# Taking the probabilities' product transposed in the three attention stages of a Perceiver-like block

## The chip, the cores and the metric

The kernel runs on one core of one Trainium2 chip, in a single launch. The metric is the device time of one execution in microseconds (us); lower is better. The engines of the core are named as in the profile: PE is TensorE (matrix products), DVE is VectorE, ACT is ScalarE, POOL is GpSimd, SP is SyncE, which issues transfers.

## The reference, cut to what matters

Six residual blocks follow each other on x of shape (32, 32, 512), each on the LayerNorm of what came before. Four of them are attentions of 16 heads with head size 32; keys are masked causally.

```python
x = x + _L0_xattn_ref(_layernorm(x), ctx_512, Wq, Wkv_expand, Wout)   # stage x0
x = x + _L0_attn_ref(_layernorm(x), Wq, Wk, Wv, Wb, bb, Wo)           # stage a0
x = x + _L0_ffn_ref(_layernorm(x), gate, up, down and their scales)   # stage f0
x = x + _L1_xattn_ref(_layernorm(x), ctx_512, Wq, Wkv_expand, Wout)   # stage x1
x = x + _L1_attn_ref(_layernorm(x), qkv_w, qkv_b, out_w, out_b, alibi_slopes)  # stage a1
x = x + _L1_ffn_ref(_layernorm(x), weight, bias)                      # stage f1

# each attention:
scores = jnp.einsum('bhqd,bhkd->bhqk', qh, kh) * inv_sqrt_d           # masked; a1 adds a bias
attn = jax.nn.softmax(scores, axis=-1)
out = jnp.einsum('bhqk,bhkd->bhqd', attn, vh)                         # a0: vh replaced by a solved U
out = out.transpose(0, 2, 1, 3).reshape(b, sq, H)
return out @ Wout.T
```

In a0 the values are first replaced by the solution of a triangular system built from a softmax of keys with keys and a gate beta.

## The kernel before, in words

The 1024 tokens are 8 tiles of 128 tokens; a tile holds 4 sequences of 32 tokens. A running number g counts 48 pieces of work, 8 tiles in each of the six stages (x0 is g = 0 to 7, a0 8 to 15, f0 16 to 23, x1 24 to 31, a1 32 to 39, f1 40 to 47). Every engine runs its own program, an order written out by hand, slot after slot; semaphores alone tie them together. A slot of g holds the attention of tile g, and beside it the projections of g + 1, the LayerNorm transposes of g + 2, the statistics of g + 3 and the rest of g - 1. Large products are split into three passes of 128x512 (`mm3`: high with high, high with low, low with high part), so every activation is split into a high part, copied by ScalarE, and a low part, the difference, taken by VectorE.

Attention of a tile (`attend`, a0's tiles one slot late) consists of 64 products of 32x32: for each head h and sequence b, the transposed probabilities `pT` are the stationary operand, the values the moving one, and the output lies with tokens on partitions, in PSUM bank `B_O`. These products have the line of the helper `blocks` (L1113), as have the scores and the steps of a0's solve. VectorE then multiplies by the reciprocal of the row sums (`o_norm`, L806; the sums come from `sum_p`, L840 and L841, off the path of the product), TensorE transposes the result in four 128x128 products with the identity (`o_transpose`, L1173), ScalarE copies its high part (`split_o`, L480), VectorE its low part (L812), and `out_project` (L999 to L1003, with `o_hi`, `o_lo` and `wt`) multiplies by the output weight into bank `B_Y`. VectorE's `residual` (L787) ends the tile.

Two kinds of slot matter. `slot(g)` serves x0, x1 and a1: TensorE's order there is scores, q projection, output transposes of g - 1, k and v projections, LayerNorm transposes of g + 2 (`ln_transpose`, L1032), attention of g, output product of g - 1. In some of them VectorE also takes the low part of a weight (`prepare`, L663). `a0_slot(g)` serves a0: key products (`score_kk`, L1134), q projection, attention of g - 1, most of the k projection, then five solve steps with other work between. A solve step passes from TensorE (L1113) to VectorE (L866, L867) to ScalarE (`next_lk`, L523) and back. VectorE's `make_l` builds the system; `stats_next` (L679) takes the statistics of tile g + 3, GpSimd turns them into a scale (L389 to L395), ScalarE's `normalise` (L453) applies it, and ScalarE works through its queue in order:

```python
                if normalised_here(g):
                    normalise(g + 3)
                next_lk(g, 0)
                split_o(g - 1)
                next_lk(g, 1)
```

f0 begins with the gate products of the first two tiles (`gate_up`, L1300), whose input is split at L684, with attention and output product of tile 15 between them.

## Time and profile before

| what | value |
|---|---|
| median of 3 runs | 793.96 us |
| the 3 runs | 795.78, 793.96, 785.76 us |
| the profiled execution | 786.82 us |
| its span, first to last instruction | 784.9 us |
| PE busy | 705.9 us, 90% of the span |
| DVE busy | 550.9 us, 70% |
| ACT busy | 279.4 us, 36% |
| POOL busy | 101.6 us, 13% |
| mean granted TensorE clock | 0.967 |

The span ends 1.92 us short of the execution's time; that rest lies around it. A busy time is the union of an engine's instructions; matrix products are pipelined, so a busy PE is not PE at its peak. In a timeline, a row has start, duration, engine, line, operation, output and inputs with partitions and shape, the count of instructions merged, and in brackets the engine's idle time just before and what ended it; "issue" is idle time with nothing found that ended it. The spacing of two starts is what an instruction costs its engine; the duration also holds the tail that overlaps the next one.

### The profile page before, as it was taken

Reading aid. Unit: us, or ns where it says so; the run is one execution under the profiler, and the core shown is the slowest. Engines: PE = TensorE matmul, PEld = TensorE weight load, DVE = VectorE, ACT = ScalarE, POOL = GpSimd, SP = SyncE. Lnnn points to the kernel's source line nnn. Section 1 sums busy time; section 2 is a strip of 40 time slices with the busy share of each in tenths; the row PEclk is TensorE's granted clock in tenths of the full one; section 3 lists DMA queues with packets and bytes.
Section 4 is the critical chain, followed back from the end, with each engine's and each line's share of the span. In section 5 each row is a group of like instructions: output and inputs, shape, how many; then the busy total and the mean of one; then the engine's idle time right before and its main releaser. Section 6 shows DMA issues by size and latency. Waiting matters only on the chain.

```text
span 784.9 us, 33893 instructions
## 1 busy us (share of the span) xinstructions
PE 705.9 (90%) x15560; PEld 583.4 (74%) x15560; DVE 550.9 (70%) x1036; ACT 279.4 (36%) x499; POOL 101.6 (13%) x191
## 2 busy tenths in 40 slices
PE   1899998989999999878979999988999999999665
PEld 1688786667777777767969898967786888888544
DVE  3799855787878888775845454459995786776545
ACT  3444314533534434433834251444441121111121
POOL 3111121120110110200001010011110010001222
PEclk9999998999999999989989999999999999999788
DMA  8232100010101001101120030033200000000011
GB/s 289 98 103 85 51 7 2 7 58 4 58 4 57 4 8 53 58 3 58 55 81 1 1 121 1 1 112 102 79 7 3 4 3 3 3 2 3 2 39 68
DMA packets 16604, 33.29 MB, mean 42 GB/s; under 512 B 2000, under 2 KB 2128, under 8 KB 16464
## 3 DMA queue, kind: packets, MB, share of 16 engines
q1 hardware_dynamic: 15952, 30.10, 11.4%
q8 instruction: 122, 2.00, 1.1%
q0 software_dynamic: 512, 1.05, 0.7%
q14 instruction: 18, 0.15, 0.1%
HBM read 29.05 MB, written 2.10 MB: 40 GB/s over the span
## 4 chain that ended last, share of the span: by engine, by line
PE 78%; DVE 9%; issue 7%; ACT 3%; DMA 2%; POOL 1%; SPq 0%; DVEq 0%; ACTq 0%; POOLq 0%
PE ps L1113 16%; PE ps L999 13%; PE ps L1003 12%; PE ps L1001 11%; PE ps L1300 10%; PE ps L1332 6%; PE ps L1032 3%; PE ps L1134 2%; PE ps L1103 2%; PE ps L1173 1%; DMA raw<-x_wq 1%; DVE stats L679 1%; PE ps L1144 1%; DMA raw<-x_wo 1%; DVE row_max L699 1%
## 5 line engine op out<-in xcount | busy, mean ns | idle before, releaser
L999 PE MATMUL ps<-wt,a_hi 128*128 128x512 f32 x256 | 108.3, 423 | 9.1 <-DVE a_lo L684 9.0
L1001 PE MATMUL ps<-wt,a_hi 128*128 128x512 f32 x256 | 103.1, 403 | 1.2 <-issue 1.2
L1003 PE MATMUL ps<-wt,a_lo 128*128 128x512 f32 x256 | 103.6, 405 | 0.3 <-issue 0.3
L1113 PEld LDWEIGHTS ps<-solve 32*32 32x32 f32 x5120 | 70.9, 106 | 26.4 <-issue 18.9
L1113 PE MATMUL ps<-solve 32*32 32x64 f32 (+1 forms) x5120 | 78.5, 213 | 12.2 <-DVE solve L858 4.4
L389 POOL TENSOR_SCALAR norm<-mean_var 128x1 f32<-128x1 f32 x48 | 12.6, 263 | 593.9 <-DVE mean_var L680 593.6
L1300 PE MATMUL ps<-a_hi,wt 128*128 128x256 f32 x320 | 75.8, 281 | 1.8 <-issue 1.8
L1300 PE MATMUL ps<-a_lo,wt 128*128 128x256 f32 x320 | 75.5, 278 | 0.0
L472 ACT ACTIVATE ex<-sc 128x512 f32<-128x512 f32 x32 | 20.2, 632 | 154.3 <-DVE sc L700 154.3
L999 PEld LDWEIGHTS ps<-wt,a_hi 128*128 128x128 f32 x256 | 49.5, 194 | 22.4 <-issue 11.7
L453 ACT ACTIVATE xn<-xres,norm 128x512 f32<-128x512 f32 x48 | 39.1, 816 | 70.7 <-POOL norm L395 70.7
L1300 PEld LDWEIGHTS ps<-a_hi,wt 128*128 128x128 f32 x320 | 60.4, 189 | 2.1 <-issue 1.8
L1300 PEld LDWEIGHTS ps<-a_lo,wt 128*128 128x128 f32 x320 | 59.9, 187 | 0.2
L999 PE MATMUL ps<-wt,o_hi 128*128 128x512 f32 x128 | 57.4, 448 | 2.1 <-issue 2.1
L1003 PEld LDWEIGHTS ps<-wt,a_lo 128*128 128x128 f32 x256 | 49.3, 192 | 13.3 <-issue 1.9
L1001 PEld LDWEIGHTS ps<-wt,a_hi 128*128 128x128 f32 x256 | 49.3, 193 | 9.6
L1332 PE MATMUL ps<-wt 128*128 128x512 f32 x192 | 47.2, 407 | 7.8 <-issue 7.8
L1001 PE MATMUL ps<-wt,o_hi 128*128 128x512 f32 x128 | 53.4, 417 | 0.6 <-issue 0.6
L1003 PE MATMUL ps<-wt,o_lo 128*128 128x512 f32 x128 | 53.8, 421 | 0.0
L459 ACT ACTIVATE a_hi<-ps 128x512 fp32r<-128x512 f32 x48 | 28.0, 589 | 61.9 <-PE ps L1032 36.6
L1332 PEld LDWEIGHTS ps<-wt 128*128 128x128 f32 x192 | 37.6, 198 | 16.6 <-issue 8.6
L684 DVE TENSOR_TENSOR a_lo<-ps,a_hi 128x512 fp32r<-128x512 f32 x48 | 32.3, 678 | 22.0 <-ACT a_hi L459 21.8
(124 smaller groups left out, 1419.7 us busy)
## 6 DMA issues: line engine op xcount, KB each, us to landing
raw<-gate_w SPq DMA_DIRECT2D x3, 1024.0 KB, 5.3
raw<-up_w SPq DMA_DIRECT2D x3, 1024.0 KB, 6.0
raw<-down_w SPq DMA_DIRECT2D x3, 1024.0 KB, 5.7
raw<-a_wqkv SPq DMA_DIRECT2D x3, 1024.0 KB, 5.4
raw<-x_wq SPq DMA_DIRECT2D x2, 1024.0 KB, 6.7
raw<-x_wo SPq DMA_DIRECT2D x2, 1024.0 KB, 5.5
raw<-a_wo SPq DMA_DIRECT2D x2, 1024.0 KB, 5.2
out<-xres SPq DMA_DIRECT2D x8, 256.0 KB, 2.0
```

What stands on the lines that cost most here:

```text
L453: nc.scalar.activation(xn[:, g % 2, :], xres[:, g % TILES, :], ACT.Identity, scale=norm[:, g % 2, 1:2], bias=norm[:, g % 2, 2:3]).then_inc ...
L459: nc.scalar.activation(a_hi[:, g % 2, :, :], ps[:, ln_bank(g), :].rearrange("p (k t) -> p k t", k=KT), ACT.Copy).then_inc(a_hi_ready, 1)
L472: nc.scalar.activation(ex[:, 0, :], sc[:, 0, :], ACT.Exp).then_inc(exp_done, 1)
L684: nc.vector.tensor_tensor(a_lo[:, g % 2, :, :], ps[:, ln_bank(g), :].rearrange("p (k t) -> p k t", k=KT), a_hi[:, g % 2, :, :].bitcast(F32 ...
L999: nc.tensor.matmul(dst, hi(k), w_hi_of(k), start=(k == 0), stop=False)
L1001: nc.tensor.matmul(dst, hi(k), w_lo_of(k), start=False, stop=False)
L1003: last = nc.tensor.matmul(dst, lo(k), w_hi_of(k), start=False, stop=(k == nk - 1))
L1032: last = nc.tensor.transpose(ps[:, ln_bank(g), P * k:P * (k + 1)], xn[:, g % 2, P * k:P * (k + 1)], ident)
L1103: last = nc.tensor.matmul(ps[:, B_Q + g % 2, :], part[:, g % 2, k, :], weight(UNITS[UNIT["sign"]][2][0], k), start=(k == 0 and j == 0), st ...
L1113: last = nc.tensor.matmul(dst(h, rows), lhs(h, rows), rhs(h, rows), start=True, stop=True)
L1300: last = nc.tensor.matmul(ps[:, bank, CHUNK * P * half:CHUNK * P * (half + 1)], slot_mem(UNITS[unit][2][0])[:, col0:col0 + P], part[:, :, ...
L1332: last = nc.tensor.matmul(ps[:, B_S + i, :], fuse[:, j, m, P * i:P * (i + 1)], weight(UNITS[unit][2][0], m % 4), start=(m == 0 and j == 0) ...
```

## The change

The values become the stationary operand and the transposed probabilities the moving one, so the product comes out transposed: channels of a head on partitions, tokens along the row, as the output product needs it. The four transposes, their buffer `o_sb` and the semaphores `o_ready` and `o_T` are gone. A token is now in a column, so the division by the row sum can no longer be done per partition afterwards: `transpose_p` takes row sums and reciprocal and multiplies the probabilities by it before it transposes them.

The four sequences have their 32 rows of the array, the four heads of a quarter their 32 columns. `attend` goes through four turns; in turn t sequence b takes the head of quarter (b + t) mod 4. Even and odd sequences write to two PSUM banks, and from the third turn on TensorE waits until the turn two back has completed (`pv_turn`). The order of the banks is changed so that each pair of output banks is adjacent, and the splits read both with a permuted view (`o_out`, `o_chunks`). ScalarE and VectorE take the split of the last tile's output at the head of a slot (in a0 ahead of the first `next_lk` and of VectorE's first solve step), and in `slot` TensorE takes the output product of g - 1 ahead of the attention of g.

```diff
--- before.py
+++ after.py
@@ -155,7 +155,6 @@
         rden = sb("rden", [P, 2, NH])
         lrow = sb("lrow", [P, NH])
         pT = sb("pT", [P, H])
-        o_sb = sb("o_sb", [P, H])
         o_hi = sb("o_hi", [P, KT, P], F32R)
         o_lo = sb("o_lo", [P, KT, P], F32R)
         solve = sb("solve", [P, 3 * H])
@@ -169,7 +168,7 @@
             "p s n -> p (s n)").rearrange("p (a m t) -> p a m t", a=2, m=MT)
 
         ps = es.enter_context(nc.psum_tensor("ps", [P, 8, 512], F32))
-        B_T, B_Q, B_K, B_V, B_S, B_KK, B_O, B_Y = range(8)
+        B_Q, B_K, B_V, B_Y, B_S, B_KK, B_O, B_T = range(8)
         B_KKS, B_QKS = B_S, B_S + 1
         GU_BANKS = (B_Q, B_K, B_V, B_O)
 
@@ -198,8 +197,8 @@
         kk_shifted, shifted, kk_exp, exp_done = sem("kk_shifted"), sem("shifted"), sem("kk_exp"), sem("exp_done")
         u0_ready, lt_ready, solve_mm, u_next, lk_ready, u_done = (
             sem("u0_ready"), sem("lt_ready"), sem("solve_mm"), sem("u_next"), sem("lk_ready"), sem("u_done"))
-        p_ready, pv_mm, o_ready = sem("p_ready"), sem("pv_mm"), sem("o_ready")
-        o_T, o_hi_ready, o_lo_ready, y_mm = sem("o_T"), sem("o_hi_ready"), sem("o_lo_ready"), sem("y_mm")
+        p_ready, pv_turn, pv_mm = sem("p_ready"), sem("pv_turn"), sem("pv_mm")
+        o_hi_ready, o_lo_ready, y_mm = sem("o_hi_ready"), sem("o_lo_ready"), sem("y_mm")
         x_new = sem("x_new")
         gu_mm, silu_ready, fused, fuse_hi, fuse_ready, down_mm = (
             sem("gu_mm"), sem("silu_ready"), sem("fused"), sem("fuse_hi"), sem("fuse_ready"), sem("down_mm"))
@@ -238,9 +237,18 @@
 
             return is_attn(g) and kind(g) == "a0"
 
-        def o_bank(g):
-
-            return B_T if is_attn(g + 1) and kind(g + 1) == "a0" else B_KK
+        def o_banks(g):
+
+            return (B_O, B_T) if is_attn(g + 1) and kind(g + 1) == "a0" else (B_KK, B_O)
+
+        def o_out(g):
+
+            even, odd = o_banks(g)
+            return ps[:, even:odd + 1, 0:KT * P // 2].rearrange("p a (m i) -> p m a i", i=S)
+
+        def o_chunks(ap):
+
+            return ap.rearrange("p k (c a i) -> p (k c) a i", a=2, i=S)
 
         def ctx_index(g):
             return g if kind(g) == "x0" else TILES + g - stage_tiles("x1")[0]
@@ -474,11 +482,10 @@
             def split_o(g):
                 if is_attn(g):
                     a = attn_index(g)
-                    act.wait_ge(o_T, a + 1)
+                    act.wait_ge(pv_mm, a + 1)
                     if a:
                         act.wait_ge(y_mm, a)
-                    nc.scalar.activation(o_hi[:], ps[:, o_bank(g), :].rearrange("p (k t) -> p k t", k=KT),
-                                         ACT.Copy).then_inc(o_hi_ready, 1)
+                    nc.scalar.activation(o_chunks(o_hi[:]), o_out(g), ACT.Copy).then_inc(o_hi_ready, 1)
 
             def take_v(g):
                 if not is_attn(g) or kind(g) == "a1":
@@ -533,8 +540,8 @@
                 nc.scalar.activation(LU[:, :, S:2 * S], heads(v_sb[:, g % 2, :]), ACT.Copy).then_inc(u0_ready, 1)
                 if normalised_here(g):
                     normalise(g + 3)
+                split_o(g - 1)
                 next_lk(g, 0)
-                split_o(g - 1)
                 next_lk(g, 1)
                 quant_quarter(*BESIDE_SOLVE[quarter_at(g, 1)])
                 next_lk(g, 2)
@@ -549,9 +556,9 @@
                 if g != SIGN_AT:
                     for name in PREPARE_AT.get(g, ()):
                         prepare(name)
+                split_o(g - 1)
                 if is_attn(g):
                     exponentials(g)
-                split_o(g - 1)
                 if is_attn(g) and normalised_here(g):
                     normalise(g + 3)
                 take_v(g + 1)
@@ -796,21 +803,11 @@
                 if normalised_here(g):
                     ln_stats(g + 3)
 
-            def o_norm(g):
-
-                if is_attn(g):
-                    a = attn_index(g)
-                    dve.wait_ge(pv_mm, a + 1)
-                    if a:
-                        dve.wait_ge(o_T, a)
-                    nc.vector.tensor_tensor(heads(o_sb[:]), heads(ps[:, B_O, :]), per_head(rden[:, 0, :]),
-                                            ALU.mult).then_inc(o_ready, 1)
-
             def split_o(g):
                 if is_attn(g):
                     dve.wait_ge(o_hi_ready, attn_index(g) + 1)
-                    nc.vector.tensor_tensor(o_lo[:], ps[:, o_bank(g), :].rearrange("p (k t) -> p k t", k=KT),
-                                            o_hi[:].bitcast(F32), ALU.subtract).then_inc(o_lo_ready, 1)
+                    nc.vector.tensor_tensor(o_chunks(o_lo[:]), o_out(g), o_chunks(o_hi[:].bitcast(F32)),
+                                            ALU.subtract).then_inc(o_lo_ready, 1)
 
             def causal_shift(g):
                 dve.wait_ge(score_mm, attn_index(g) + 1)
@@ -831,14 +828,12 @@
 
                 a = attn_index(g)
                 dve.wait_ge(exp_done, a + 1)
+                step(nc.vector.tensor_reduce(den[:, 0, :], heads(ex[:, 0, :]), AX_X, ALU.add))
+                step(nc.vector.reciprocal(rden[:, 0, :], den[:, 0, :]))
+                step(nc.vector.tensor_tensor(heads(ex[:, 0, :]), heads(ex[:, 0, :]), per_head(rden[:, 0, :]), ALU.mult))
                 if a:
                     dve.wait_ge(pv_mm, a)
                 nc.vector.transpose(pT[:], ex[:, 0, :]).then_inc(p_ready, 1)
-
-            def sum_p():
-
-                step(nc.vector.tensor_reduce(den[:, 0, :], heads(ex[:, 0, :]), AX_X, ALU.add))
-                step(nc.vector.reciprocal(rden[:, 0, :], den[:, 0, :]))
 
             def make_l(g):
 
@@ -871,13 +866,10 @@
                 if g == BESIDE_SOLVE_FROM:
                     clip_quarter(0, *BESIDE_SOLVE[0])
                 make_l(g)
-                if attends_late(g - 1):
-                    sum_p()
-                o_norm(g - 1)
                 stats_next(g)
+                split_o(g - 1)
                 solve_step(g, 0)
                 rotate_q(g + 1)
-                split_o(g - 1)
                 solve_step(g, 1)
                 take_rest(g + 1)
                 quarter_beside_solve(g, 0)
@@ -894,16 +886,12 @@
             def slot(g):
                 if attends_late(g - 1):
                     residual(g - 2)
-                    sum_p()
-                o_norm(g - 1)
+                split_o(g - 1)
                 if is_attn(g):
                     alibi_shift(g) if kind(g) == "a1" else causal_shift(g)
                 stats_next(g)
                 if is_attn(g):
                     transpose_p(g)
-                split_o(g - 1)
-                if is_attn(g):
-                    sum_p()
                 for name in PREPARE_AT.get(g, ()):
                     prepare(name)
                 rotate_q(g + 1)
@@ -989,7 +977,7 @@
 
         @block.tensor
         def _(pe):
-            issued = {"ln_T": 0, "o_T in bank T": 0}
+            issued = {"ln_T": 0, "o in bank T": 0}
 
 
 
@@ -1017,8 +1005,8 @@
             def bank_T_free():
                 if issued["ln_T"]:
                     pe.wait_ge(a_ready, issued["ln_T"])
-                if issued["o_T in bank T"]:
-                    pe.wait_ge(o_lo_ready, issued["o_T in bank T"])
+                if issued["o in bank T"]:
+                    pe.wait_ge(o_lo_ready, issued["o in bank T"])
 
             def ln_transpose(g):
                 pe.wait_ge(xn_ready, g + 1)
@@ -1084,7 +1072,7 @@
                 if is_attn(g) and kind(g) == "a0":
                     a = attn_index(g)
                     pe.wait_ge(beta_w_ready, 1)
-                    pe.wait_ge(o_ready, a - 1)
+                    pe.wait_ge(o_lo_ready, a - 1)
                     yield from mm3(ps[:, B_O, 0:NH], lambda k: a_hi[:, g % 2, k, :], lambda k: a_lo[:, g % 2, k, :],
                                    lambda k: beta_w[:, 0, k, :], lambda k: beta_w[:, 1, k, :], KT, beta_mm)
 
@@ -1161,20 +1149,6 @@
                 if half:
                     last.then_inc(score_mm, 1)
 
-            def o_transpose(g):
-                if not is_attn(g):
-                    return
-                pe.wait_ge(o_ready, attn_index(g) + 1)
-                if o_bank(g) == B_T:
-                    bank_T_free()
-                else:
-                    pe.wait_ge(o_lo_ready, attn_index(g))
-                for k in range(KT):
-                    last = nc.tensor.transpose(ps[:, o_bank(g), P * k:P * (k + 1)], o_sb[:, P * k:P * (k + 1)], ident)
-                last.then_inc(o_T, 1)
-                if o_bank(g) == B_T:
-                    issued["o_T in bank T"] = attn_index(g) + 1
-
             def out_project(g):
                 if not is_attn(g):
                     return
@@ -1215,20 +1189,32 @@
                 a = attn_index(g)
                 pe.wait_ge(p_ready, a + 1)
                 if a:
-                    pe.wait_ge(o_ready, a)
+                    pe.wait_ge(o_lo_ready, a)
+                if B_T in o_banks(g):
+                    bank_T_free()
+                    issued["o in bank T"] = a + 1
                 if a == 2 * TILES:
                     pe.wait_ge(fused, MT * TILES // CHUNK)
                 if kind(g) == "a0":
                     pe.wait_ge(u_done, 2 * (a0_index(g) + 1))
-                    rhs = lambda h, r: LU[r, h, S:2 * S]
                 else:
                     pe.wait_ge(v_ready, a + 1)
-                    rhs = lambda h, r: v_sb[r, g % 2, S * h:S * (h + 1)]
                 if g + 1 in A0:
                     pe.wait_ge(beta_ready, a0_index(g + 1) + 1)
-                blocks(col(ps[:, B_O, :]), col(pT), rhs).then_inc(pv_mm, 1)
-
-
+
+                for turn in range(BPT):
+                    if turn >= 2:
+                        pe.wait_ge(pv_turn, (BPT - 1) * a + turn - 1)
+                    for m in range(KT):
+                        for b in range(BPT):
+                            c = (b + turn) % BPT
+                            h = BPT * m + c
+                            rows, cols = slice(S * b, S * (b + 1)), slice(S * h, S * (h + 1))
+                            values = LU[rows, h, S:2 * S] if kind(g) == "a0" else v_sb[rows, g % 2, cols]
+                            place = S * (m * BPT // 2 + b // 2)
+                            last = nc.tensor.matmul(ps[S * c:S * (c + 1), o_banks(g)[b % 2], place:place + S], values,
+                                                    pT[rows, cols], start=True, stop=True)
+                    last.then_inc(pv_mm if turn == BPT - 1 else pv_turn, 1)
 
             def a0_slot(g):
                 k, v, y = k_project(g + 1), v_project(g + 1), out_project(g - 1)
@@ -1238,7 +1224,6 @@
                     attend(g - 1)
                 issue(k, 8)
                 solve_step(g, 0)
-                o_transpose(g - 1)
                 issue(k)
                 solve_step(g, 1)
                 issue(y, 2)
@@ -1264,15 +1249,14 @@
                 issue(q_project(g + 1))
                 if attends_late(g - 1):
                     attend(g - 1)
-                o_transpose(g - 1)
                 issue(k_project(g + 1))
                 issue(v_project(g + 1))
                 issue(beta_project(g + 1))
                 if transposed_here(g):
                     ln_transpose(g + 2)
+                issue(out_project(g - 1))
                 if is_attn(g) and not attends_late(g):
                     attend(g)
-                issue(out_project(g - 1))
                 qk_transpose(g + 1)
                 sign_project(g)
 
@@ -1286,7 +1270,7 @@
                 elif n == 2:
                     pe.wait_ge(shifted, 2 * TILES)
                 elif n == 3:
-                    pe.wait_ge(o_ready, 2 * TILES)
+                    pe.wait_ge(o_lo_ready, 2 * TILES)
                 if n >= 4:
                     pe.wait_ge(fused, n - 3)
                 if m == 0:
@@ -1309,7 +1293,6 @@
             gate_up(0, 0)
             attend(2 * TILES - 1)
             gate_up(0, 1)
-            o_transpose(2 * TILES - 1)
             gate_up(0, 2)
             issue(out_project(2 * TILES - 1))
             for c in range(TILES // CHUNK):
```

## Rows read from the trace of the kernel before

**Rows 1.** Windows: us, busy PE, PEld, DVE, ACT, POOL, granted clock, DMA, GB/s
```profile
62.97:73.67 10.70, 10.70 (x301) 8.73 (x305) 10.49 (x17) 5.03 (x8) 1.83 (x5) 1.00 0.34 108
85.76:96.47 10.71, 10.71 (x300) 8.72 (x304) 8.44 (x16) 3.02 (x7) 1.05 (x3) 1.00 0.01 3
...
632.41:647.33 14.92, 14.92 (x319) 12.11 (x323) 11.80 (x20) 2.65 (x4) 1.05 (x3) 1.00 0.01 3
```

**Rows 2.** Timeline of TensorE in an a1 slot: start, us, line, operation
```profile
640.69 0.60 PE L1173 MATMUL ps<-cst,o_sb 128*128 128x128 f32 x4
...
641.04 0.48 PE L999 MATMUL ps<-wt,a_hi 128*128 128x512 f32 x1
...
641.36 0.40 PE L1001 MATMUL ps<-wt,a_hi 128*128 128x512 f32 x1
641.60 0.40 PE L1003 MATMUL ps<-wt,a_lo 128*128 128x512 f32 x1
...
646.73 0.60 PE L1032 MATMUL ps<-cst,xn 128*128 128x128 f32 x4
...
647.26 1.29 PE L1113 MATMUL ps<-v_sb,pT 32*32 32x32 f32 x128
...
648.48 0.50 PE L999 MATMUL ps<-wt,o_hi 128*128 128x512 f32 x1
```

**Rows 3.** Timelines: first scores of x0, and VectorE in an a1 slot
```profile
25.30 1.29 PE L1113 MATMUL ps<-kT,qT 32*32 32x32 f32 x128 [1.72 <-DVE kT L748]
...
637.27 0.68 DVE L806 TENSOR_TENSOR o_sb<-ps,rden 128x512 f32<-128x512 f32 x1
...
643.27 0.25 DVE L841 RECIPROCAL rden<-den 128x16 f32<-128x16 f32 x1
643.56 0.69 DVE L729 TENSOR_TENSOR q_sb<-ps,solve 128x512 f32<-128x512 f32 x1
```

**Rows 4.** Timelines of two steady a0 slots, all engines
```profile
277.33 0.69 DVE L697 SCALAR_TENSOR_TENSOR sc<-ps,cst 128x512 f32<-128x512 f32 x1 [1.35 <-PE ps L1134]
...
312.79 0.65 DVE L840 TENSOR_REDUCE den<-ex 128x16 f32<-128x512 f32 x1
...
314.37 0.68 DVE L679 BATCH_NORM_STATS2 stats<-xres 128x6 f32<-128x512 f32 x1
...
316.63 0.81 ACT L453 ACTIVATE xn<-xres,norm 128x512 f32<-128x512 f32 x1 [4.50 <-POOL norm L395]
...
317.36 0.64 ACT L523 ACTIVATE solve<-ps 128x256 f32<-128x256 f32 x2
317.77 1.99 PE L1113 MATMUL ps<-solve 32*32 32x64 f32 x128 [0.87 <-ACT solve L523]
317.88 0.59 ACT L480 ACTIVATE o_hi<-ps 128x512 fp32r<-128x512 f32 x1
...
319.12 0.44 DVE L866 STREAM_TRANSPOSE solve<-ps 128x256 f32<-128x256 f32 x1
...
319.90 0.39 ACT L523 ACTIVATE solve<-ps 128x256 f32<-128x256 f32 x1 [1.42 <-DVE solve L867]
```

**Rows 5.** Timeline where a0 ends and f0 begins
```profile
362.38 0.65 DVE L684 TENSOR_TENSOR a_lo<-ps,a_hi 128x512 fp32r<-128x512 f32 x1
...
363.14 0.36 PE L1300 MATMUL ps<-a_hi,wt 128*128 128x256 f32 x1 [1.77 <-issue]
```

**Rows 6.** Timeline of TensorE where a1 ends and f1 begins
```profile
726.12 1.29 PE L1113 MATMUL ps<-kT,qT 32*32 32x32 f32 x128
...
731.78 1.93 PE L1113 MATMUL ps<-v_sb,pT 32*32 32x32 f32 x128 [2.38 <-DVE pT L836]
...
742.83 0.77 PE L999 MATMUL ps<-wt,o_hi 128*128 128x512 f32 x1 [0.61 <-issue]
...
747.99 0.39 PE L1103 MATMUL ps<-late_slot,a_hi 128*128 128x512 f32 x1
```

**Rows 7.** A window at the end of a1 (columns as in rows 1)
```profile
731.50:736.50 5.00, 4.72 (x135) 4.08 (x136) 2.33 (x5) 1.30 (x2) 2.06 (x3) 0.50 0.02 3
```

## The prediction

> **What bounds the kernel now.** I read the page first, then the windows of single slots (a slot is the work of one tile), then the timelines inside them. On the page TensorE is by far the busiest engine, with VectorE second (the table above). This average mixes three kinds of slot, and the windows separate them [rows 1]. In an a1 slot TensorE is busy for 14.92 of 14.92 us and VectorE for 11.80: TensorE alone sets the pace. A late x0 slot is alike (10.71 of 10.71, VectorE 8.44). But an x0 slot in which VectorE also splits a weight has VectorE busy for 10.49 of 10.70 us: there both are full, and what TensorE saves VectorE keeps. The third kind is the a0 slot. The reader should follow there the chain from VectorE's row sums to the second solve step: TensorE idles 0.87 us ahead of that step, waiting for ScalarE's copy, which itself stood behind the normalisation of a later tile, which waited for GpSimd [rows 4]. At the end of a1 the timeline shows TensorE waiting 2.38 and later 0.61 us [rows 6].
>
> **The a1 slot, and others bound by TensorE.** From the output's transposes to the first product after them 0.35 us pass, 640.69 to 641.04 [rows 2]. That product then runs 0.32 us until the next one, where the spacing inside a product run is 0.23: 0.09 more. Attention's 64 small products start 0.53 us after the four LayerNorm transposes, 646.73 to 647.26, 0.18 more than the 0.35 that four transposes take by themselves. In the new order the output product follows the LayerNorm transposes, attention follows it, and the next tile's scores follow attention with no large product between; the entry of 0.18 falls away. So a slot loses 0.35 + 0.09 + 0.18 = 0.62 us. Attention itself takes 1.22 us (647.26 to 648.48), 19 ns a product; four neighbours still use four different row and column groups, so I leave that as it is.
>
> Is VectorE then late? From the start of the scores, with 1.4 us for them and the split of the last tile's output, three softmax steps of 0.7, the statistics 0.9, then row sums, reciprocal (643.27 to 643.56) and the new multiplication, 0.7 + 0.3 + 0.7 [rows 3], and the transpose 0.7, the probabilities are ready after about 6.8 us; TensorE asks for them after 13, so the six microseconds of other products between hide the three operations. If that cover were gone, a slot would lose the 1.7 us. Thirteen slots are of this kind: three at the end of x0, ten from the sixth x1 tile to the seventh a1 tile: 13 x 0.62 = 8.1 us. In one of them the product of ones also waits for a residual, which now comes 1.2 us sooner: 0.8. Together **-8.9**.
>
> **The turns.** The two new waits inside attention stop TensorE until a turn that lies two back has completed. Nothing in the trace of before waits for TensorE on TensorE. Lower bound: a turn of 16 products is 0.30 us and its end shows 0.07 us after the next start (the block's 1.29 against 1.22), so the first turn is over at 0.37, and the third would begin at 0.61: 0. Upper bound: each wait empties the pipe, twice the 0.35 us that four transposes cost, 0.7 a slot. The block's short tail is the nearer row; I take 0.1 a slot in the thirteen: **+1.3**. Behind the wait stands the rest of attention and the next tile's scores.
>
> The Trainium skill, "TensorE: Matmul & The Clock Gate", section "The cost: per-tile semaphore tail", gives 126 ns measured for a group of 16 with one increment at its end. By that, an estimate, a turn's signal is out at 0.30 + 0.13 = 0.43, ahead of the third turn, and the sum would carry 0 in place of 1.3; no row here shows such a signal.
>
> **Slots that VectorE fills.** In x0's tiles 1 to 4 and x1's first five, the normalising of the output (0.68) goes and the multiplication of the probabilities comes (0.69, by an operation of the same kind and size) [rows 3]: 0. Their TensorE savings become idle time ahead of the scores. The first tile of x0 and of x1 has no earlier output whose normalising falls away, and its scores already wait for VectorE, 1.72 us in x0 [rows 3]: the multiplication adds 0.7 twice, **+1.4**.
>
> **The a0 slots.** Two things happen.
> First, three operations (1.7 us) go ahead of the probabilities' transpose at the end of the slot, and after it stand the split of the next input and a weight quarter, then the shift of the next key product. VectorE idles 1.35 us ahead of that shift [rows 4], so 1.7 - 1.35 = 0.35 us of delay is left.
> Second, the order after VectorE has made L. Before, row sums start at 312.79, statistics at 314.37, the solve step after it. Now statistics start at 312.79, but the output's split is queued ahead of the solve step, and ScalarE's half of that split stands behind the normalisation, which waits for GpSimd. From [rows 4]: statistics to normalisation 316.63 - 314.37 = 2.26; normalisation to the next ScalarE work 317.36 - 316.63 = 0.73; split on ScalarE to the end of VectorE's 319.12 - 317.88 = 1.24; VectorE's solve step to ScalarE's copy 319.90 - 319.12 = 0.78; copy to TensorE 317.77 - 317.36 = 0.41. Sum 5.42, so the second solve step starts at 318.21 instead of 317.77: 0.44 later. Nothing that follows on TensorE has slack to give it back, and what the removed transposes save falls into the idle time ahead of that step. Per slot 0.79; the first a0 slot has no row sums to lose and pays 1.0; in two slots TensorE itself stopped inside the first solve step and hides most. 5 x 0.79 + 0.4 + 0 + 1.0 = **+5.3** (from 0, if the order costs nothing, to 7 x 0.79 + 1.0 = 6.5).
>
> **Entry of f0.** The first gate product starts 0.11 us after the split of its input ends (362.38 + 0.65 to 363.14) [rows 5]. That split stands behind the probabilities' transpose: +1.7; between there and the last output product the transposes fall out: -0.44. The stage's first half waits for that product: **+1.3** (0 to 1.7).
>
> **The end of a1.** Here the new order pays most. Before, attention of the last tile started at 731.78, behind it came the output product of the tile before, then its residual, and VectorE's normalising of the last output stood behind that residual; the last output product ran from 742.83 to 747.99 [rows 6], that is 16.7 to 21.9 us after the last scores at 726.12. Now, counted from those scores: output product of the tile before at 1.8 to 4.7; probabilities at 6.7; attention to 8.0; ScalarE's split to 8.8; VectorE, after the input's split and the residual, to 9.6; last output product from 9.65, 2.9 us at 2.4 GHz or 5.1 at 1.2, as before. It ends at 12.5 to 14.8: 9.4 to 7.1 less. I take **-7.5**, near the end with the slow clock, since an idle stretch of 2 us remains and that of before was followed by it [rows 6, 7].
>
> **Sum.** -8.9 + 1.3 + 1.4 + 5.3 + 1.3 - 7.5 = -7.1 us. Against the profiled execution (span 784.9, 786.82 with what lies around it) that is 779.7. The four times of before lie at two levels, 785.76 and 786.82, 793.96 and 795.78, mean 790.6; I forecast 7.1 below that mean, rounded: **783 us**, 0.9% less. About 2% is what a measurement of this kernel can tell from no change.
>
> **Rivals.**
> *The clock falls in a0 (slower).* TensorE's idle time ahead of the second solve step grows from 0.87 by the 0.35 of the transposes and by 0.79 to 2.0 us. For it: the gap of 2.38 us at the end of a1 lies ahead of a window of 5.00 us at a granted 0.50, the lower level of 1.2 GHz [rows 6, 7]; against it: 0.87 us had no such result, and a0 is otherwise dense. Price: 5 us at half speed is 2.5 us of work per slot; in all eight slots +20, 803; in four, 793. [...] The Trainium skill, "TensorE: Matmul & The Clock Gate", section "What's actually happening", has the array run at 1.2 GHz after idling; the trace agrees (0.50). Chance 0.15.
> *a0 and f0 cost nothing*, because stops of TensorE fall elsewhere and hide the longer chain: 783 - 6.6 = 776. For it: two a0 slots already hide it. Against: the chain of [rows 4] is tight. Chance 0.17.
> *The turns empty the pipe*: 13 x 0.7 in place of 1.3, +7.8: 791. Against: the short tail of a block. Chance 0.1.
> *The change doesn't do what it says at the end*: the last output product still waits for a residual: +7.5, 790. Against: the order of VectorE's queue. Chance 0.08.
> The forecast has 0.5. Its own range is 776 to 790; with the rivals and the two levels of before, **771 to 799**. Faster by over 2% (below 778): most of the second case and a tenth of the forecast, 0.19. Slower by over 2% (above 810): the clock in every a0 slot and more, 0.06. Same 0.75.
>
> **What would show it.** Right: no product with the identity and the output; a1 slots of 14.3 us, fully busy; late x0 slots of 10.1; a0 gap ahead of the second solve step near 2 us, behind ScalarE's copy, at a granted 1.00; VectorE's split of the output waiting for ScalarE there; last output product 10 us after the last scores. Wrong: attention blocks well above 1.3 us (turns), TensorE waiting for VectorE in a1, half clock in a0, or a0 slots no longer than before.

## The result, and the profile after

After the change the median of 4 runs is 856.18 us (851.81 to 860.45); that of before, measured beside it, 793.47 (785.76 to 795.78). The ratio is 1.0808, 95% interval 1.0706 to 1.0911: slower by 8%, outside the range of the prediction. Ratios, here and below, compare the fast runs of both kernels alone, so they are not exactly the quotients of the medians. The profiled execution took 852.5 us with a span of 850.5.

The page after, first part and TensorE's clock in 40 slices:

```profile
span 850.5 us, 33562 instructions
...
PE 724.4 (85%) x15432; PEld 600.7 (71%) x15432; DVE 554.5 (65%) x1036; ACT 283.4 (33%) x499; POOL 110.6 (13%) x191
...
PEclk9897889799997998997989999999799999988989
```

TensorE has 128 products fewer than before (15,560 there) and is nevertheless busy 18.5 us longer, at a mean granted clock of 0.920 instead of 0.967; and it idles 126.1 us (850.5 - 724.4), before 79.0. So two things happened: it stands more, and it runs slower.

Where it stands, the groups of TensorE's instructions by line and shape show (busy us, mean ns of one | idle just before, and what ended it). `blocks` is now L1101, attention's products have a line of their own, L1215:

```profile
L1101 PE MATMUL ps<-solve 32*32 32x64 f32 x4096 | 77.2, 236 | 20.1 <-ACT solve L530 13.0 <-issue 5.1 <-DVE solve L853 1.9
...
L1101 PE MATMUL ps<-kT,qT 32*32 32x32 f32 x3072 | 38.4, 203 | 50.7 <-issue 43.9 <-DVE kT L755 6.7
L1215 PE MATMUL ps<-pT,v_sb 32*32 32x32 f32 x3072 | 32.1, 194 | 2.6 <-DVE pT L836 2.6
```

The same three groups of before:

```profile
L1113 PE MATMUL ps<-solve 32*32 32x64 f32 x4096 | 67.8, 218 | 11.7 <-DVE solve L858 4.4 <-issue 3.7 <-ACT solve L523 3.6
L1113 PE MATMUL ps<-kT,qT 32*32 32x32 f32 x3072 | 31.8, 194 | 9.9 <-DVE kT L748 5.8 <-issue 4.1
L1113 PE MATMUL ps<-v_sb,pT 32*32 32x32 f32 x3072 | 31.5, 195 | 2.4 <-DVE pT L836 2.4
```

The product that was changed costs what it did, 194 ns and 2.6 us of idle time for all of it: the turns cost nothing that counts. The loss lies ahead of and inside the *scores*, which the change does not touch: 43.9 us ended by "issue", that is by nothing that the trace shows, against 4.1. A second, smaller loss is ScalarE's copy in a0, 13.0 us against 3.6.

TensorE's timeline of two x1 tiles shows a tile without such a stop and one with it:

```profile
644.24 1.34 PE L1215 MATMUL ps<-pT,v_sb 32*32 32x32 f32 x128
645.50 3.70 PE L1327 MATMUL ps<-raw,ones 128*128 128x512 f32 x8
649.14 1.29 PE L1101 MATMUL ps<-kT,qT 32*32 32x32 f32 x128
...
657.98 1.34 PE L1215 MATMUL ps<-pT,v_sb 32*32 32x32 f32 x128
659.17 0.58 PE L1101 MATMUL ps<-kT,qT 32*32 32x32 f32 x44
661.88 0.92 PE L1101 MATMUL ps<-kT,qT 32*32 32x32 f32 x84 [2.13 <-issue]
```

In the first tile the product of ones lies between attention and scores; in the second they are neighbours, and TensorE stands 2.13 us in the middle of a block of equal products that wait for nothing, after 44 of 128 records. After 13 of the 18 stops inside the scores TensorE goes at half speed for a while, here after one of 1.66 us (large products start 0.42 us apart, 0.24 in [rows 2]):

```profile
695.85 0.77 PE L1101 MATMUL ps<-kT,qT 32*32 32x32 f32 x67 [1.66 <-issue]
...
697.22 0.63 PE L991 MATMUL ps<-wt,a_lo 128*128 128x512 f32 x1
697.64 0.63 PE L987 MATMUL ps<-wt,a_hi 128*128 128x512 f32 x1
```

The window behind it has a granted clock of 0.69, part of it at each of the two levels. After the five others the clock stays full, as in the second window, behind a stop of 1.88 us (columns as in [rows 1]):

```profile
696.50:702.00 5.50, 5.50 (x31) 4.33 (x19) 5.12 (x10) 1.25 (x2) 1.44 (x3) 0.69 0.02 6
729.25:733.00 3.75, 3.75 (x64) 3.12 (x65) 2.96 (x6) 0.63 (x1) 0.02 (x1) 1.00 0.02 4
```

The trace of before held the warning. Between the attention of x0's first tile and the scores of its second there is no output product, and there the same stop stands, in TensorE's timeline of *before*. The prediction rests on no row of this stretch:

```profile
31.35 1.29 PE L1113 MATMUL ps<-v_sb,pT 32*32 32x32 f32 x128
32.60 0.57 PE L1113 MATMUL ps<-kT,qT 32*32 32x32 f32 x43
35.36 0.92 PE L1113 MATMUL ps<-kT,qT 32*32 32x32 f32 x85 [2.19 <-issue]
```

The steady a0 slot, after, against [rows 4] (VectorE and ScalarE, then TensorE):

```profile
316.29 0.65 DVE L686 BATCH_NORM_STATS2 stats<-xres 128x6 f32<-128x512 f32 x1
...
318.52 0.82 ACT L461 ACTIVATE xn<-xres,norm 128x512 f32<-128x512 f32 x1 [3.09 <-POOL norm L403]
319.24 0.58 ACT L488 ACTIVATE o_hi<-ps 128x512 fp32r<-128x512 f32 x1
...
319.85 0.69 DVE L809 TENSOR_TENSOR o_lo<-ps,o_hi 128x512 fp32r<-128x512 f32 x1 [2.70 <-ACT o_hi L488]
...
321.24 0.38 ACT L530 ACTIVATE solve<-ps 128x256 f32<-128x256 f32 x1 [1.42 <-DVE solve L862]
...
321.68 3.52 PE L1101 MATMUL ps<-solve 32*32 32x64 f32 x128 [1.90 <-ACT solve L530]
```

The chain is the forecast one: the second solve step starts 321.68 - 316.29 = 5.39 us after the statistics, 5.42 were summed, and waits 1.90 us where 2.0 was expected. But the step then lasts 3.52 us where it took 1.99 before, and the window over it has a granted clock of 0.67:

```profile
321.68:326.68 5.00, 5.00 (x140) 4.82 (x140) 2.96 (x8) 1.15 (x3) 1.27 (x1) 0.67 0.01 3
```

TensorE at the entry of f0, against [rows 5], and at the end of a1, against [rows 6]:

```profile
405.92 0.36 PE L1284 MATMUL ps<-a_hi,wt 128*128 128x256 f32 x1 [3.50 <-issue]
...
797.80 1.14 PE L1101 MATMUL ps<-kT,qT 32*32 32x32 f32 x112
800.89 0.33 PE L1101 MATMUL ps<-kT,qT 32*32 32x32 f32 x16 [1.94 <-issue]
...
806.63 1.34 PE L1215 MATMUL ps<-pT,v_sb 32*32 32x32 f32 x128 [2.02 <-DVE pT L836]
...
810.03 0.77 PE L987 MATMUL ps<-wt,o_hi 128*128 128x512 f32 x1 [1.29 <-DVE o_lo L809]
```

### The profile page after: what moved, and what is told of

Read it like the earlier page. It is cut to its first block, busy times and chain, and to the rows that moved or that the text cites. A ratio compares the mean times of both kernels' runs of the same rounds, so it can differ in the third digit from the quotient of the medians.

```text
span 850.5 us, 33562 instructions
## 1 busy us (share of the span) xinstructions
PE 724.4 (85%) x15432; PEld 600.7 (71%) x15432; DVE 554.5 (65%) x1036; ACT 283.4 (33%) x499; POOL 110.6 (13%) x191
## 3 DMA queue, kind: packets, MB, share of 16 engines
q8 instruction: 121, 1.98, 1.0%
## 4 chain that ended last, share of the span: by engine, by line
PE 66%; DVE 15%; issue 12%; ACT 3%; POOL 2%; DMA 2%; SPq 0%; DVEq 0%; ACTq 0%; POOLq 0%
PE ps L1101 12%; PE ps L987 11%; PE ps L991 10%; PE ps L1284 10%; PE ps L989 9%; PE ps L1315 5%; PE ps L1215 3%; PE ps L1020 2%; PE ps L1122 1%; PE ps L1091 1%; DVE stats L686 1%; DVE row_max L706 1%; DVE sc L704 1%; DVE wt L670 1%; DMA raw<-x_wq 1%
## 5 line engine op out<-in xcount | busy, mean ns | idle before, releaser
L987 PE MATMUL ps<-wt,a_hi 128*128 128x512 f32 x256 | 117.2, 458 | 9.0 <-DVE a_lo L691 8.0
L991 PE MATMUL ps<-wt,a_lo 128*128 128x512 f32 x256 | 110.3, 431 | 2.0 <-issue 2.0
L989 PE MATMUL ps<-wt,a_hi 128*128 128x512 f32 x256 | 110.6, 432 | 0.0
L1101 PE MATMUL ps<-solve 32*32 32x64 f32 (+1 forms) x5120 | 88.1, 227 | 20.4 <-ACT solve L530 13.0
L1101 PEld LDWEIGHTS ps<-solve 32*32 32x32 f32 x5120 | 80.4, 116 | 35.1 <-issue 18.2
L397 POOL TENSOR_SCALAR norm<-mean_var 128x1 f32<-128x1 f32 x48 | 12.6, 263 | 626.8 <-DVE mean_var L687 626.5
L1101 PE MATMUL ps<-kT,qT 32*32 32x32 f32 x3072 | 38.4, 203 | 50.7 <-issue 43.9
L1101 PEld LDWEIGHTS ps<-kT,qT 32*32 32x32 f32 x3072 | 33.9, 114 | 54.7 <-issue 46.8
L987 PEld LDWEIGHTS ps<-wt,a_hi 128*128 128x128 f32 x256 | 54.5, 213 | 24.0 <-issue 11.2
L991 PEld LDWEIGHTS ps<-wt,a_lo 128*128 128x128 f32 x256 | 54.0, 211 | 15.5 <-issue 1.3
L989 PEld LDWEIGHTS ps<-wt,a_hi 128*128 128x128 f32 x256 | 54.9, 215 | 12.3 <-issue 1.0
```

Source lines behind the costliest of these rows:

```text
L397: nc.gpsimd.tensor_scalar(norm[:, b, 0:1], mean_var[:, b, 1:2], EPS, None, ALU.add).then_inc(pool_step, 1)
L987: nc.tensor.matmul(dst, hi(k), w_hi_of(k), start=(k == 0), stop=False)
L989: nc.tensor.matmul(dst, hi(k), w_lo_of(k), start=False, stop=False)
L991: last = nc.tensor.matmul(dst, lo(k), w_hi_of(k), start=False, stop=(k == nk - 1))
L1101: last = nc.tensor.matmul(dst(h, rows), lhs(h, rows), rhs(h, rows), start=True, stop=True)
```

## The experiments

**The theories.** *Supply:* TensorE's instructions run out. A block of 64 small products is 128 matmul and 128 weight-load records in 1.2 us; with two blocks next to each other 512 instructions go in 2.4 us, and the next ones have not been brought. Then the loss goes when large products lie between the blocks, in whichever kernel, and the half clock is its consequence. *Turns:* the new product, its waits or its two banks delay what follows. *VectorE:* the longer way to the probabilities delays the slots. *a0 order:* the a0 part of the loss comes from the split ahead of the first solve copy.

### The order put back (e1)

```diff
-                issue(out_project(g - 1))
                 if is_attn(g) and not attends_late(g):
                     attend(g)
+                issue(out_project(g - 1))
```

> The transposed product with its turns stays; only the order of two lines goes back, so that the 12 products of the output projection lie again between a tile's attention and the next tile's scores. Supply theory (TensorE stops for lack of instructions when two blocks of 64 small products follow each other, and the clock falls after the stop): the 43.9 us of idle time without a releaser at the scores fall below 8, the granted clock rises from 0.92 to 0.96 or more, and the time falls from 856 to between 785 and 800; the a0 loss of about 9 us stays. Turn theory (the waits between turns or the products off the diagonal of the array hold up what follows): the stops move to the output products behind attention, 840 to 855. VectorE theory (row sums and the multiplication ahead of the transpose now lie on the path): attention waits 1.7 us a slot for the probabilities, 830 to 850.

Measured: 802.03 us, ratio 1.0163 (1.0109 to 1.0217), 2 us above the range expected. Of the 63 us 51 (by the ratios, 0.0645 of 793) to 54 (by the medians) are gone with the transposed product and its turns still in place, so the turn theory falls. In the group of the scores "issue" falls from 43.9 to 5.9 us:

```profile
L1101 PE MATMUL ps<-kT,qT 32*32 32x32 f32 x3072 | 33.2, 198 | 11.8 <-DVE kT L755 5.9 <-issue 5.9
L1215 PE MATMUL ps<-pT,v_sb 32*32 32x32 f32 x3072 | 33.0, 197 | 12.6 <-DVE pT L836 10.3 <-issue 2.2
```

Both kernels have the same 15,432 matmul records. The span is 50.6 us shorter; TensorE's busy time falls by 24.5 us (724.4 to 699.9), its idle time by 26.1: TensorE idles 38.9 us less at the scores (50.7 to 11.8), and attention's new wait takes 10.0 of that back (2.6 to 12.6). So half of the loss was standing, the other half the same instructions at a lower clock. Two windows show what the transposed product does where the order is that of before, an a1 slot and an x0 slot in which VectorE splits a weight (columns as in [rows 1]):

```profile
640.34:654.84 14.50, 14.50 (x309) 11.78 (x309) 10.91 (x31) 2.64 (x4) 1.44 (x3) 1.00 0.01 2
65.64:76.64 11.00, 10.37 (x291) 8.39 (x291) 10.66 (x17) 5.02 (x8) 2.20 (x5) 1.00 0.34 105
```

The a1 slot is 0.42 us shorter than the 14.92 of [rows 1]. The x0 slot is 0.30 longer than the 10.70 there: attention, which waited for nothing in it, now waits 0.62 us for the probabilities, which VectorE finishes later (10.3 us in the group above). Over the whole stages it is more. From the first attention of x0 to its last 81.3 us pass before (31.35 to 112.64) and 85.5 in e1 (31.50 to 116.97), in x1 84.6 (532.83 to 617.42) and 92.5 (547.85 to 640.34), in one trace each.

### The order alone, in the kernel before (e2)

```diff
                 if transposed_here(g):
                     ln_transpose(g + 2)
+                issue(out_project(g - 1))
                 if is_attn(g) and not attends_late(g):
                     attend(g)
-                issue(out_project(g - 1))
```

> The kernel before with the swap of order alone: output products of the last tile ahead of attention, the old product, with its four output transposes, without turns. Supply theory: stops of 1.5 to 4 us appear inside the scores in most of the 16 slots of x0, x1 and a1, 35 to 45 us of idle time without a releaser, the granted clock falls to 0.93, and the time is 835 to 860, although nothing of the new product is in it. Turn theory and VectorE theory: no stops, 785 to 795.

Measured: 849.25 us, ratio 1.0741 (1.0645 to 1.0836). The kernel before, with its old product and its transposes, becomes nearly as slow as the changed one by this one move, with the same stops:

```profile
L1113 PE MATMUL ps<-kT,qT 32*32 32x32 f32 x3072 | 37.6, 201 | 49.5 <-issue 44.4 <-DVE kT L748 4.4
```

### Three and six products between the blocks (e3, e4)

```diff
-                issue(out_project(g - 1))
+                y = out_project(g - 1)
+                issue(y, 9)
                 if is_attn(g) and not attends_late(g):
                     attend(g)
+                issue(y)
```

e4 has 6 in place of 9. Of the twelve output products three, or six, then lie between attention and the next scores.

> The changed kernel, with nine of the twelve output products ahead of attention and three between attention and the next scores (0.7 us that need six instructions). Supply theory: a part of each stop is given back, stops of about 0.5 to 1.5 us where 1.5 to 4.6 stood, 800 to 830. If the stop comes from the direct neighbourhood of two blocks alone (a mode or a drain at the border), three products between are as good as twelve: no stops, 785 to 800. Turn theory: no change, 850.

> The changed kernel with six of the twelve output products ahead of attention and six between attention and the next tile's scores. Supply theory (TensorE has used up its instructions after two blocks of small products close together, and large products give time to bring more): stops ahead of or inside the scores were 1.5 to 4.6 us with none between, 0.8 to 1.5 with three, none with twelve; three products take 0.7 us, so with six nearly all is gone: stops of 0 to 0.5 us, 802 to 812 us. Rival, the clock (a stop of any length is followed by half clock, so the loss does not fall with the stop's length): stops of some tenths remain and the time stays above 815.

Measured: e3 826.49 us, ratio 1.0464 (1.0404 to 1.0524); e4 812.44 us, ratio 1.0284 (1.0187 to 1.0382). The loss falls with each step, 1.0808, 1.0464, 1.0284, and 1.0163 with twelve (e1). One place followed through, the a1 tile whose scores stop with 50 of 128 records to go, in the changed kernel, in e3 and in e4:

```profile
726.51 0.86 PE L1101 MATMUL ps<-kT,qT 32*32 32x32 f32 x78
729.25 0.64 PE L1101 MATMUL ps<-kT,qT 32*32 32x32 f32 x50 [1.88 <-issue]
```

```profile
703.80 0.87 PE L1101 MATMUL ps<-kT,qT 32*32 32x32 f32 x78
705.68 0.64 PE L1101 MATMUL ps<-kT,qT 32*32 32x32 f32 x50 [1.02 <-issue]
```

```profile
706.97 0.87 PE L1101 MATMUL ps<-kT,qT 32*32 32x32 f32 x78
708.15 0.64 PE L1101 MATMUL ps<-kT,qT 32*32 32x32 f32 x50 [0.31 <-issue]
```

Three large products take 0.7 us, and the stop shrinks by 0.86 and 0.71: work put between the blocks fills the stop. And the stop does not move: in all three it lies after record 78. In the other a1 tiles too the counts left are the same in all three kernels (106, 33, 89, 16). That made the next test possible. The size expected for e4 holds in a1 roughly (0.26 to 0.83 us, up to 0.5 were expected); in x0 and x1 it does not, where several of 2.3 to 3.3 us remain. These are seen in the longest of e4's four executions alone, the profiled one of 823.36 us; the others took 807.00 to 813.38.

### The whole program moved by 40 pairs (e9)

```diff
             pe.wait_ge(consts_loaded, 16)
+            for _ in range(20):
+                nc.tensor.matmul(ps[0:S, B_V, 0:S], ident[0:S, 0:S], ident[0:S, 0:S], start=True, stop=True)
```

> The changed kernel with 20 more products of 32x32 (40 matrix instructions, 40 weight loads, 0.4 us) once, at the very beginning of TensorE's program; nothing else changes. Packet theory (TensorE's instructions come in packets of 256, and a stop lies where one packet ends and the next has not come): every packet border moves by 40 pairs to earlier work, so each stop in the scores leaves 40 more of the 128 still to do, modulo 128: in a1 the stops that left 50, 106, 33, 89 and 16 now leave 90, 18, 73, 1 and 56. Time about as the changed kernel, 845 to 865 us. Rival (the stop belongs to the work itself, a semaphore or a count of small products since the last large one): the stops stay at 50, 106, 33, 89 and 16.

Measured: 843.75 us (2 runs), ratio 1.0616 (1.0458 to 1.0774), not told from the changed kernel, whose interval overlaps; 845 to 865 us were expected. The stops in a1's scores:

```profile
720.92 1.44 PE L1101 MATMUL ps<-kT,qT 32*32 32x32 f32 x90 [2.14 <-issue]
...
739.35 0.34 PE L1101 MATMUL ps<-kT,qT 32*32 32x32 f32 x17 [1.96 <-issue]
...
755.35 1.19 PE L1101 MATMUL ps<-kT,qT 32*32 32x32 f32 x73 [2.05 <-issue]
...
771.86 1.28 PE L1101 MATMUL ps<-kT,qT 32*32 32x32 f32 x128
775.33 0.73 PE L987 MATMUL ps<-wt,a_hi 128*128 128x512 f32 x1 [2.19 <-issue]
...
792.97 0.97 PE L1101 MATMUL ps<-kT,qT 32*32 32x32 f32 x56 [2.26 <-issue]
```

Expected were 90, 18, 73, 1, 56; found 90, 17, 73, 0, 56. Where one record was to be left, the stop stands right behind the block, 2.19 us ahead of the next large product. Two more a1 tiles shift alike, from 12 records left to 51 and from 67 to 107. Forty pairs at the start of the program move these stops by forty pairs, one record more or less, some 700 us later. So they belong to no semaphore and no operand, but to a border in the instruction stream.

The kept trace shows the border and what is waited for. Counting every recorded instruction of TensorE (products, weight loads, semaphore instructions), the number that ran ahead of a stop leaves the rest 193 when divided by 256, in all 18 stops inside the scores of the changed kernel and in all of e9. And ahead of each of the 18 a packet of the instruction queue (q8 on the page) ends 1.2 to 1.6 us before TensorE goes on.

### The a0 order put back as well (e5)

To e1, in a0's slots:

```diff
-                split_o(g - 1)
                 next_lk(g, 0)
+                split_o(g - 1)
```

on ScalarE, and on VectorE the low part of the split moved back behind `rotate_q` in the same way.

> As the run with the order of the two lines put back, and in a0 the split of the last tile's output also goes back behind the first copy of the solve on ScalarE and behind the rotation of q on VectorE. By the chain that the prediction gave for a0 (the split queued behind the normalisation of a later tile), TensorE's wait for ScalarE ahead of the second solve step falls from 1.3 to 1.9 us a slot to 0.4 to 0.9, and the time is 6 to 14 us below the run with the two lines alone. If the wait comes from VectorE's later start of the slot instead (three operations ahead of the transpose), it stays above 1.2 us and the time falls by less than 3 us.

Measured: 792.91 us, ratio 1.0072 (1.0021 to 1.0122); e1, measured beside it, has 1.0163. In the group of the solve steps the wait for ScalarE's copy, 12.2 us in e1, is gone:

```profile
L1101 PE MATMUL ps<-solve 32*32 32x64 f32 x4096 | 69.6, 220 | 10.6 <-issue 8.3 <-DVE solve L853 2.2
```

So the a0 order costs 7 us by the ratios and 9 by the medians (802.03 - 792.91). What is left, both orders as before and only the product transposed, gains nothing. Its a1 slots keep the 14.50, but the entry of f0 and the end of a1 pay for the later probabilities:

```profile
371.25 0.55 PE L1284 MATMUL ps<-a_hi,wt 128*128 128x256 f32 x1 [3.50 <-issue]
...
744.51 1.75 PE L1215 MATMUL ps<-pT,v_sb 32*32 32x32 f32 x128 [5.50 <-DVE pT L836]
```

Before, these waits were 1.77 [rows 5] and 2.38 [rows 6].

### Better orders (e6, e7, e8)

e7 is e5 with `issue(out_project(g - 1))` ahead of `attend(g)` in the last a1 tile alone, which no scores follow; e8 is the kernel before with that same move and nothing else; e6 is e5 with

```diff
-                if is_attn(g) and not attends_late(g):
-                    attend(g)
-                issue(out_project(g - 1))
+                y = out_project(g - 1)
+                issue(y, None if g == LAST_A1 else 3)
+                if is_attn(g) and not attends_late(g):
+                    attend(g)
+                issue(y)
```

so that three products cover the 0.62 us wait and nine stay between the blocks.

> The kernel with both orders put back, and then three of the twelve output products ahead of attention, nine behind it, and all twelve ahead of the last tile's attention in a1, which no scores follow. The three take 0.7 us, as long as attention waits for the probabilities in x0 and x1 (0.62 us a tile). If TensorE sets the pace there: 0.62 x 8 to 10 tiles = 5 to 6 us, and 4 at the end, 781 to 784 us. If VectorE sets the pace there (it does three operations more ahead of the transpose), the wait only moves to another place: 4 us from the end alone, 786 to 789. By the supply theory nine between cost nothing.

> The kernel with both orders put back, and only in the last a1 tile the output product of the tile before ahead of attention. There TensorE waited 5.50 us for the probabilities, then ran attention 1.7, that output product 5.1 at the lower clock, waited 1.71 and ran the last output product. With 2.9 to 5.1 us of it moved into the gap: 3 to 5 us less, 786 to 790 us against 792.9. If the last output product then waits for VectorE's residual instead: 0 to 1 us.

> The kernel before, with its transposes, and only in the last a1 tile the output product of the tile before ahead of attention. If the gain forecast for the end of a1 comes from this order and not from the transposed product, it appears here too: the product fills the 2.38 us in which TensorE waits for the probabilities, the normalising no longer stands behind a residual (2.11 us of waiting): 4 to 6.5 us less, 784 to 787 against 790.4. If it needs the transposed product (no normalising between attention and the split), 0 to 2 us less.

Measured, against 788.39 us of before: e6 789.04 us, 0.9987 (0.9936 to 1.0038); e7 791.90, 1.0036 (0.9989 to 1.0084); e8 784.33, 0.9990 (0.9949 to 1.0031). None can be told from the kernel before, and the intervals overlap that of e5: the gains expected, 3 us and more, do not show in the time. The traces show that the moves act. In e7 the last output product starts 744.47 - 733.69 = 10.8 us after the last scores (in e5 753.12 - 737.14 = 16.0):

```profile
733.69 1.29 PE L1101 MATMUL ps<-kT,qT 32*32 32x32 f32 x128
...
741.06 1.34 PE L1215 MATMUL ps<-pT,v_sb 32*32 32x32 f32 x128 [2.10 <-DVE pT L836]
...
744.47 0.76 PE L987 MATMUL ps<-wt,o_hi 128*128 128x512 f32 x1 [1.29 <-DVE o_lo L809]
```

In e8 the last one starts 15.1 us after the scores, 1.6 sooner than before: TensorE waits 3.01 us ahead of the moved product (at 737.30). The profile names no releaser there, but VectorE's low part of the output, which that product waits for, ends 0.11 us earlier (736.54 + 0.65). In e6 the place followed above still stops 0.17 us with nine products between. No version beats the kernel before by more than a measurement can tell; the transposed product in its best order is worth nothing that shows here.

## Why the prediction was wrong

**The step that failed** is in the a1 slot: "attention follows it, and the next tile's scores follow attention with no large product between; the entry of 0.18 falls away". The sum went by the rows at the old borders and took TensorE's order as free. Instead, where two blocks of small products meet, TensorE stands for 1.5 to 4.6 us waiting for its next instructions, in 17 tiles beside the one of x0 where it stood before, and after most of these stops its clock is halved for a while. Together this costs 51 to 54 us (e1), and 59 in the kernel before (e2, 849.25 against 790.44 measured beside it). No rival had this mechanism; the one that named the clock looked for it in a0 only.

**The rest of the a1 slot** came as forecast: the transposes are worth 0.42 us a slot (e1), their 0.35 and 0.09 less what attention costs more. VectorE's three further operations are hidden there, TensorE does not wait for it.

**The turns** cost 0.05 us a slot: attention's start to the next product is 1.27 us in e1 (640.34 to 641.61), 1.22 before. That is midway between the lower bound of 0 and the 0.1 taken.

**Slots that VectorE fills** were put at 0 and cost 0.30 each (e1): VectorE has the same amount of work there, but the three operations lie on the way from scores to attention, and there the cover of "six microseconds of other products" is gone. The late x0 slots, counted among the thirteen that gain, wait too (0.61 us at 99.20 in e1). This term is the second that failed: x0 and x1 together are 12 us longer in e1 and 10 in e5 (85.5 and 90.4 us). How much of that is VectorE's lateness was not separated: in x1 of e1 two stops of 1.73 and 2.26 us are left inside the scores, where before had two of 0.78 and 1.08.

**a0** was right in its chain (5.39 against 5.42, wait 1.90 against 2.0), but both terms of its price were mis-sized. The order, 0.44 a slot, costs 1.0: from the first key product of a0's first tile to that of its eighth 221.7 us pass in e1 (126.49 to 348.23) and 214.7 in e5 (127.45 to 342.12). The later probabilities, 0.35 a slot, cost nothing that shows: before, the same stretch took 216.0 (120.80 to 336.80; one trace each). So the 5.3 came near the 7 to 9 measured (e5) by two errors of opposite sign. The slow solve step at 0.67 shows that the rival "the clock falls in a0" acts in some slots; behind the same wait of 1.90 us at 296.23 in e1 the granted clock is 1.00. How much of the difference it makes was not separated.

**The entry of f0** costs 3.50 - 1.77 = 1.7, the upper bound; 1.3 was taken.

**The end of a1** does what was said, with the new order: last output product 12.2 us after the start of the last scores (810.03 - 797.80), 1.94 of them the stop, against 16.7 before. But it takes the order and the product with its early split together: the order alone brings 1.6 us (e8, 15.1), the product with the old order 0.7 (e5, 16.0), both 5.9 (e7, 10.8).

Without the stops the forecast gain would still not have come. e7, which leaves out both losing orders and keeps the one at the end of a1, is at 1.0036 (0.9989 to 1.0084), where 0.9% less was forecast.

## What to carry to other kernels

Before moving a long product away from between two blocks of small ones, count instructions per microsecond on both sides, not busy time: the long products are also the time in which the next instructions arrive. A stop inside a run of equal products that nothing in the trace releases is a sign of it, and one place in the old trace where the new neighbours already meet (here the first tiles of x0) prices the new order better than any sum. To prove it, shift the whole program by a known number of instructions and see whether the stops shift with it.

## What the runs showed of the hardware

**Instructions come in packets, and TensorE can outrun them.** The page after lists a queue for them (packets, MB, share of 16 engines):

```profile
q8 instruction: 121, 1.98, 1.0%
```

121 packets for 2 x 15,432 records of matmuls and weight loads are 255 a packet, of 1.98 MB / 121 = 16.4 KB; the rest of 193 modulo 256 (e9) shows the border at every 256 instructions. The Trainium skill, "Runtime: NRT & Kernel Launch", section "Instruction fetch mechanics", has instructions refilled in 16 KiB blocks of 256 while the engine executes the one before, the cost mostly hidden. The trace agrees with the size; hidden it is only while a block lasts long enough. In a1 a packet of small products alone is 1.2 us of work (128 pairs by the spacing of their blocks), and the stop after it is 1.6 to 2.4 us; with three large products in it (0.23 us each) the work is 1.9 and the stop 0.8 to 1.5; with six 2.6 and 0.3 to 0.8; with nine 3.2 and 0.17. An estimate from these rows: a packet that lasts under some 3 us makes TensorE stand for the rest. The times of the packets agree with it. In 13 of the 18 stops of the changed kernel the instruction packet starts 0.6 to 1.0 us after TensorE passed the border before, takes 0.9 to 1.4 us, and TensorE goes on 2.9 to 3.7 us after that border.

**Five of the eleven stops in x0 and x1 are longer**, 2.9 to 4.6 us. Weight transfers run in these stages (DMA share 0.34 in the x0 slot of [rows 1], 0.01 in the a1 slot). In these five stops 379 to 524 weight packets (q1) lie between the border and the start of the instruction packet, which starts 1.8 to 3.9 us after the border; in the thirteen others there is none. No run moved the transfers, so that they delay the packet is argued, not shown.

**The clock falls after many such stops**, and this nearly doubles the loss (24.5 us of busy time beside 26.1 of idle time, e1): behind one of 1.66 us the window shown has a granted 0.69, behind the a0 wait of 1.90 0.67, while the a1 and x0 slots shown of e1 have 1.00. It does not fall after each: it stayed at 1.00 behind one of 1.88 us in a1, and in e3 behind six of the seven stops of 0.8 to 1.5 us there.
